# Fourth attention of a gated transformer: the order of the score products over TensorE's row groups

## What was changed

The loop over the row groups j moves from the outside to the inside. Neighbouring products then lie in different row groups and PSUM banks. The last product of each bank comes at the end of the tile, and the wait for the tile before becomes one wait for all four of its banks.

```diff
                 if t < NT:
-                    for j in range(4):
-                        if t >= 1:
-                            pe.wait_ge(a["p_ready"], 4 * (t - 1) + j + 1)
-                        g = slice(32 * j, 32 * j + 32)
-                        for c in range(KC):
-                            for u in range(2):
-                                for b in range(BT):
-                                    at = (2 * c + u) * P + b * S
-
-                                    for n, (ki, qi) in enumerate(((0, 1), (1, 0), (0, 0))):
+                    if t >= 1:
+                        pe.wait_ge(a["p_ready"], 4 * t)
+                    for c in range(KC):
+                        for u in range(2):
+                            for b in range(BT):
+                                at = (2 * c + u) * P + b * S
+
+                                for n, (ki, qi) in enumerate(((0, 1), (1, 0), (0, 0))):
+                                    for j in range(4):
+                                        g = slice(32 * j, 32 * j + 32)
                                         ins = mm(ps[:, j, at:at + S],
                                                  Kq[g, ki, c, BT * t + b, 2 * u:2 * u + 2, :].rearrange("p m s -> p (m s)"),
                                                  q16[g, qi, c, t * P + b * S:t * P + (b + 1) * S], n == 0, n == 2)
-                        ins.then_inc(a["sc_full"], 1)
+                                        if (c, u, b, n) == (KC - 1, 1, BT - 1, 2):
+                                            ins.then_inc(a["sc_full"], 1)
```

## The program it belongs to

```python
q = q.reshape(b, n, 32, 8).transpose(0, 2, 1, 3)
...
q = _rmsnorm(q)
k = _rmsnorm(k)
scores = jnp.einsum('bhnd,bhmd->bhnm', q, k) * scale
attn = jax.nn.softmax(scores, axis=-1)
out = jnp.einsum('bhnm,bhmd->bhnd', attn, v)
```

## The kernel as it stood

| what | value |
|---|---|
| median of 3 runs | 941.35 us (940.5 to 941.76) |
| profiled execution | 939.21 us, its span 937.3 us |
| TensorE matmul busy | 808.5 us (86%) |
| VectorE busy | 574.1 us (61%) |
| ScalarE busy | 386.7 us (41%) |
| mean granted TensorE clock | 0.854 |
| score products of this attention | 768, 36.8 us busy, 704.3 to 762 us |
| pv products of this attention | 512 records, to 769 us |

### One profiled run, no edit

How to read it: one execution, slowest core, us unless ns; L and a number is a source line. 1 busy time by engine, 2 the same in 40 slices (tenths; PEclk the granted TensorE clock), 3 DMA queues, 4 the chain that set the end, 5 groups by cost and what they waited for, 6 DMA issues and landing times.

```text
span 937.3 us, 15540 instructions
## 1 busy us (share of the span) xinstructions
PE 808.5 (86%) x5472; PEld 619.1 (66%) x5472; DVE 574.1 (61%) x1230; ACT 386.7 (41%) x738; POOL 242.6 (26%) x358
## 2 busy tenths in 40 slices
PE   5888778688999999999956885999729999899996
PEld 4666634455777777777734664887629996666664
DVE  4778434761566666666657895336881236188885
ACT  2543111236333333333353212434253323399995
POOL 5101511345222222222142233222210111034440
PEclk9969679579999999999967657999865557999999
DMA  9500000001111111111200000100000000001111
GB/s 365 167 1 2 1 1 0 1 3 32 34 44 39 50 50 34 51 50 34 73 1 23 2 1 1 34 21 14 1 0 3 2 2 23 0 23 45 34 34 45
DMA packets 10762, 31.46 MB, mean 34 GB/s; under 512 B 1432, under 2 KB 2608, under 8 KB 10104
## 3 DMA queue, kind: packets, MB, share of 16 engines
q1 hardware_dynamic: 10568, 29.72, 10.0%
q0 software_dynamic: 144, 1.05, 0.3%
HBM read 29.71 MB, written 1.05 MB: 33 GB/s over the span
## 4 chain that ended last, share of the span: by engine, by line
PE 61%; DVE 19%; ACT 12%; issue 5%; POOL 2%; DMA 1%; ACTq 1%; DVEq 0%; POOLq 0%
PE ps L491 58%; ACT kpair_r L982 3%; ACT act_s L1250 3%; DVE x L1356 3%; DVE xn L1278 2%; DVE st L1359 2%; ACT vpair L982 1%; ACT kpair L1206 1%; PE ps L505 1%; DMA x<-x_dram 1%; POOL mid_t L389 1%; DVE probs L1391 1%; PE ps L613 1%; DVE mx L1390 1%; DVE mv L1360 1%
## 5 line engine op out<-in xcount | busy, mean ns | idle before, releaser
L491 PE MATMUL ps<-qT_r,probs_r 128*128 128x512 f32 x640 | 185.2, 394 | 4.2 <-DVEq L1362 3.1
L491 PEld LDWEIGHTS ps<-qT_r,probs_r 128*128 128x128 f32 x640 | 121.0, 189 | 30.7 <-issue 3.2
L1079 ACT ACTIVATE act_s<-ps 128x512 f32<-128x512 f32 x72 | 43.0, 598 | 121.0 <-PE ps L491 121.0
L491 PE MATMUL ps<-probs_r 128*128 128x512 f32 x224 | 91.0, 447 | 2.2 <-DVE hid_h_r L1461 2.2
L1569 DVE TENSOR_TENSOR mid_t<-act_s,ps 128x512 f32<-128x512 f32 x56 | 38.5, 688 | 75.3 <-ACT act_s L1079 75.3
L346 POOL TENSOR_SCALAR ve<-mv 128x1 f32<-128x1 f32 x64 | 16.1, 251 | 232.8 <-DVE mv L1360 228.5
L491 PE MATMUL ps<-xn_r,probs_r 128*128 128x512 f32 x224 | 68.9, 389 | 0.0
L491 PE MATMUL ps<-kpair_r,probs_r 128*128 128x512 f32 x192 | 64.8, 446 | 1.6 <-DVE kpair_r L1770 1.5
L368 POOL TENSOR_TENSOR probs_r<-wring,probs_r 128x512 fp32r<-128x512 f32 x28 | 36.5, 1305 | 102.8 <-ACT probs_r L982 102.7
L982 ACT ACTIVATE probs_r<-hid_h 128x512 fp32r<-128x512 f32 x56 | 35.4, 633 | 66.8 <-DVE hid_h L1577 66.8
L491 PE MATMUL ps<-qT,kpair 32*128 32x64 f16 (+1 forms) x1024 | 50.1, 269 | 12.6 <-DVE qT L1695 5.6
(11 more groups left out here) (258 smaller groups left out, 1634.5 us busy)
## 6 DMA issues: line engine op xcount, KB each, us to landing
wring<-w_dram SPq DMA_DIRECT2D x28, 384.0 KB, 3.1
wring<-w_dram SPq DMA_DIRECT2D x24, 256.0 KB, 2.6
late<-late_dram SPq DMA_DIRECT2D x1, 5243.0 KB, 26.6
rows<-rows_dram SPq DMA_DIRECT2D x1, 1316.5 KB, 13.4
ctxT<-ctxT_dram SPq DMA_DIRECT2D x2, 512.0 KB, 8.7
x<-x_dram POOLq DMA_DIRECT2D x1, 1024.0 KB, 7.8
ctx<-ctx_dram SPq DMA_DIRECT2D x1, 1024.0 KB
out_dram<-x SPq DMA_DIRECT2D x8, 128.0 KB, 1.9
```

Of the source, the lines that this page charges most:

```text
L491: return pe.matmul(o, lhsT, rhs, start=start, stop=stop, skip_group_check=True)
L1079: nc.scalar.activation(sbuf_s[:, k % 2, :], ps[:, bank(k), :], ACT.Silu).then_inc(f["act"], 1)
```

## Timing with the edit

Change in run time: -2.5%.

The changed kernel takes 917.5 us (median; 913.01 to 918.42) against 940.92 us before, measured beside it: 23.4 us less, ratio 0.9752, 95% interval 0.9715 to 0.9788. Its profiled execution took 913.01 us.

The account below looks back on a forecast made before the run. The prediction took TensorE's gapless products to bound the stage: 10.5 us saved on scores minus 2.7 us of one idle wait, about 8 us less. It forecast 933 us, 80% between 922 and 944.5 us.

Parts of the forecast that it names:

- the mechanism: In the score products: one after another in one row group before, they can overlap when row groups go by turns.
- the size of the saving: Score products: from 46 to 32 ns each, 3.1 us a tile, 1.3 us saved eight times, 10.5 us.
- The first attention's row: Profile row of another attention, two row groups by turns: at most 1.18 us for 32 records of 128 columns, 37 ns each.
- weight loading as a bound: Assumed bound of the third attention's fp32 products, eased by fp16; if it already held the 46 ns score products, nothing saved.
- The cost of the later release: After the first tile: exponentials wait for the whole tile, TensorE idles once for 2.7 us; later hidden behind pv's 3.6 us.
- The rival: Score products already held by feeding or weight loads: nothing saved, 944 us, or 956 at 62 ns; slower had chance 0.23.
- the third attention's fp32 products: Another attention, four row groups by turns: 1.99 us for 32 records of 64 columns, 62 ns each, assumed bound by weight loading.
- The clock: TensorE's clock, 0.50, could rise with denser work, shortening pv until exponentials bound the tile; a small chance.

## Review

### Why the prediction had the mechanism right and the size wrong

- **The main cause.** Before, 24 products in a row lay in one row group and streamed their 64 queries one after another, 53 ns each; only at each of the three changes of row group in a tile did four products overlap. By turns, the four row groups stream at the same time, each still at 53 ns a product. In the first microsecond of a tile's scores TensorE took up 19 products before, 38 with two groups by turns and 76 with four. A tile's 96 score products fell from 4.59 to 1.39 us, with two groups by turns they took 2.46 us, and with one group but the PSUM banks still by turns 5.22 us (and the kernel 945.78 us against 938.28 us before). These times add up: the products of one group take 96 x 53 ns or 5.1 us, of each of four groups 24 x 53 ns or 1.3 us, and each time has some 0.1 us on top; the order of before has 0.64 us less by its three changes, two groups by turns 0.21 us less by one. The Trainium skill's page "TensorEngine Tiling (Array Packing)", section "Theoretical Speedup", gives up to 4x for a small dimension of at most 32, which here is the contraction. The trace agrees for the pace, 19 to 76 products in a microsecond; the 96 products of a tile show 3.3x, since the order of before already overlapped a little.

- **The step that failed** is the size of the saving. The prediction was 933 us, with 922 us as the lower end of its range, and 917.5 us were measured. It took 32 ns a product, 3.1 us a tile and 10.5 us in all, as if four groups by turns went only some 1.4 times as fast as one. Measured are 14.5 ns, 1.39 us a tile and 25.2 us in all: two tiles ran together before in 8.83 us and saved 2 x 3.02 us, six saved 3.20 us each. With the right size, 25.2 less the idle 2.1 us gives 23.1 us; the stage lost 23.0 and the medians differ by 23.4.

- **Why it was mis-sized.** The prediction took its pace from two other attentions. The first attention's row showed 37 ns for a record of 128 columns. The prediction said that this is half the time per column and more, and then took 32 ns, close to the time per record, for products of half as many columns. By column it is 0.29 ns, thus 18.5 ns for 64: 1.8 us a tile, 2.6 us saved eight times, less 2.7: some 18 us, and 923 us. Neither row was a price of these products, though: both are fp32, and an fp32 product leaves two records (the loops of both attentions issue 16 products a tile, and the trace has 32 records). The nearer row was that of the products themselves, 46 ns in one row group. A quarter of it is 11.5 ns, 1.1 us a tile, 3.3 us saved eight times, less 2.7: about 918 us. That this hits the measured 917.5 us so closely is luck in part, since 1.39 us a tile and 2.1 us of idling were measured. The prediction also feared weight loading as a bound. Halving the stream cut a product in its row group from 53 to 27 ns, so the loads did not set the pace before; nor do they with four groups and 64 columns, where each group keeps its 53 ns.

- **The cost of the later release** was right in kind and 0.6 us too large: the prediction had TensorE idle once, for 2.7 us after the first tile, and the exponentials hidden afterwards behind the products with the values (pv). The trace has 2.12 us once, and none later. The four exponentials run in 2.06 us rather than 4 x 0.60 us, so they overlap a little.

- **The rival** that ended slower had the products held by feeding or by the load of weights, 944 to 956 us. The pace with four groups, 14.5 ns, rules it out for these fp16 products. Why the third attention's fp32 products with the same shape and four groups by turns take 62 ns a record, two records a product, at the same clock was not tried and stays open.

- **The clock**, to which the prediction gave a small chance of rising, stayed at 0.50 through the stage, with 4.93 us a tile as with 8.13 us.

### What to carry to other kernels

Where small contractions fill only one row group, let neighbouring products go round the groups, and let each group write a PSUM bank of its own; then size the gain as stream time divided by groups. Take the pace from where products of one row group begin (here 53 ns for 64 columns), not from the mean of a block that changes groups (46 ns), and carry it over only from products of the same type, per streamed column. Look at what the later release of the banks exposes: here the 2.06 us of exponentials fit behind 3.54 us of other TensorE work and cost 2.1 us just once. A pace that halves when the streamed columns are halved, as here, tells that the stream is the bound and can be overlapped.

### What was not expected of the hardware

- In the order of before, the products did not run strictly one after another. At each change of row group four products overlapped: 42 were taken up in two microseconds, against 38 when a tile stays in one row group. That is why a tile's scores took 4.59 us and not 5.22, and why its mean, 46 ns a product, lies below what a product takes. Going round the PSUM banks within one row group changed nothing in the pace, 19 products in the first microsecond in both.
- A product of 64 columns in one row group takes 53 ns at the granted clock 0.50, the level of 1.2 GHz. The Trainium skill's page "TensorE: Matmul & The Clock Gate", section "Back-to-back issue gap", has N / 1.2 ns at that level, which gives an estimate of 53 ns for 64 columns. The trace agrees.
- With 32 columns and four row groups by turns, TensorE went from 7.1 ns a product at the start of a tile to 8.6 ns, where the streams alone would ask for 6.7 ns. The cause stays open.
